# Cross-attention and mixture of experts: exponentials, first gate, third x tile, root and loop extras reordered across the engines

### Which function is being tuned?

```python
# x: (4, 512, 512), ctx_1024: (4, 512, 256), 8 experts, hidden 256, top 2
q, k = ctx @ Wq.T + bq, ctx @ Wk.T + bk
attention = softmax(q @ k.T)                       # (4, 512, 512)
x = x + einsum('bln,bmn->blm', layernorm(x), attention)
xt = layernorm(x).reshape(-1, 512)                 # 2048 rows
scores = sigmoid(xt @ gate.T)
sel = top_k(scores + expert_bias, 2)
xb = (xt[token] * score of the pair).astype(bfloat16)      # 4096 pairs
routed = (silu(xb @ w1[e].T) * (xb @ w3[e].T)) @ w2[e].T    # the pair's expert e, in bfloat16
shared = (silu(xt @ shared_w1.T) * (xt @ shared_w3.T)) @ shared_w2.T
out = x + shared + both routed rows of each token
```

### Which lines change?

No operation is added to or taken out of what is computed; only one operation is cut in two. On ScalarE the exponential of each gate moves ahead of work that stood before it: of `x_hi` in round 1, of `x_hi` and the scalings of row tile 3 of batch 0 for the second gate, and of the first shared silu for the last. On TensorE the first gate and its turn come one attention tile later, the last attention tile's first half stands ahead of the transposes of batch B - 2, and the second half of these stands behind two steps of `shared_up`. On VectorE the top 2 of batch 0 moves from the end of round 1 into round 2, the x tile 1 of the last batch goes ahead of the row normalisation of batch B - 2, the last top 2 goes ahead of the first shared product, and two pieces of the routed loop go to other tiles, the split of sw2 as two halves. On GpSimd the root of the last batch's variance is taken between the sends of batch 1.

```diff
--- before.py
+++ after.py
@@ -485,8 +485,9 @@
             send_rows(0, 3, T)
             rstds(2, stat2, stat2_ready, var2, var2_made, rstd2, rstd2_ready)
             scale_rows(1)
-            send_rows(1)
+            send_rows(1, 0, 3)
             rstds(3, stat2, stat2_ready, var2, var2_made, rstd2, rstd2_ready)
+            send_rows(1, 3, T)
             pool.wait_ge(swlo_ready, NC)
             load_experts(4, 6)
             pool.wait_ge(proj_done, 2 * B)
@@ -630,13 +631,14 @@
                 shift_x(j, 2, T)
                 if j == B - 2:
                     w_hi()
+                x_hi(j + 1, 1, T - 1)
                 if 1 <= j < B - 2:
                     gate_exp(j - 1)
-                x_hi(j + 1, 1, T - 1)
             p_out(B - 1, 0, T)
-            scale_rows(0, 2, T)
+            scale_rows(0, 2, 3)
+            gate_exp(B - 3)
             x_hi(B - 1, T - 1, T)
-            gate_exp(B - 3)
+            scale_rows(0, 3, T)
             shift_x(B - 1, 0, T)
             scale_rows(B - 3, 0, T)
             x_out(B - 2, 0, T)
@@ -664,9 +666,8 @@
                 act.wait_ge(sw2_in, 16)
                 nc.scalar.activation(sw2h_sb[:, :, :], sw2_sb[:, :, :], ACT.Copy).then_inc(sw2hi_ready, 1)
 
-            shared_silu(0, 1)
             gate_exp(B - 1)
-            shared_silu(1, 2)
+            shared_silu(0, 2)
             scale_rows(B - 1, 0, T)
             shared_hi(0, 2)
             for n in range(2, SH_FIRST - 1):
@@ -872,6 +873,8 @@
                     ln1_end(0)
                 if j >= 1:
                     x1(j - 1, 2, 3)
+                if j == 2:
+                    top2(0)
                 p_out(j, 2, T)
                 if j >= 1:
                     x1(j - 1, 3, T)
@@ -895,8 +898,6 @@
                 if j + 2 < B:
                     ln1_stats(j + 2, 0, T)
                     ln1_end(j + 2)
-                if 1 <= j < B - 2:
-                    top2(j - 1)
             x1(B - 2, 2, 3)
             w_lo(0, 2)
             p_out(B - 1, 0, T)
@@ -905,8 +906,8 @@
             top2(B - 3)
             x1(B - 1, 0, 1)
             positions(B - 3)
+            x1(B - 1, 1, 2)
             ln2(B - 2)
-            x1(B - 1, 1, 2)
             x_out(B - 2, 0, 2)
             x1(B - 1, 2, 3)
             x_out(B - 2, 2, T)
@@ -932,8 +933,8 @@
                 nc.vector.tensor_tensor(shl_sb[n // HC][:, n % HC, :], sg_sb[n % 2],
                                         shh_sb[:, n // HC, n % HC, :].bitcast(F32), ALU.subtract).then_inc(sh_ready, 1)
 
+            top2(B - 1)
             shared_gate(0, 1)
-            top2(B - 1)
             positions(B - 1)
             shared_gate(1, 2)
             step(nc.vector.tensor_scalar(count_i[:, :], count_f[:, :], float(P - 1), None, ALU.add))
@@ -1005,11 +1006,12 @@
                     dve.wait_ge(sg_ready, SH_FIRST + 1)
                     nc.vector.tensor_tensor(sg_sb[SH_FIRST % 2], sg_sb[SH_FIRST % 2], SU[SH_FIRST][1][:, :],
                                             ALU.mult).then_inc(product_ready, 1)
-                if i == 7:
+                if i == 9:
                     shared_lo(SH_FIRST)
-                if i == RING + 6:
+                if i in (RING + 9, RING + 13):
+                    m = (i - RING - 9) // 4
                     dve.wait_ge(sw2hi_ready, 1)
-                    nc.vector.tensor_tensor(sw2l_sb[:, :, :], sw2_sb[:, :, :], sw2h_sb[:, :, :].bitcast(F32),
+                    nc.vector.tensor_tensor(sw2l_sb[:, m, :], sw2_sb[:, m, :], sw2h_sb[:, m, :].bitcast(F32),
                                             ALU.subtract).then_inc(sw2lo_ready, 1)
 
             last = HC * B - 1
@@ -1167,13 +1169,13 @@
                 if j >= 1:
                     x_transpose(j - 1, 2, T)
                 attend(j, 1, NC // 2, NC)
+                attend(j, 2)
                 if j == 1:
                     gate(0)
-                attend(j, 2)
+                p_transpose(j + 1, 0, 2 if j + 2 < B else T)
+                attend(j, 3)
                 if j == 1:
                     gate_turn(0)
-                p_transpose(j + 1, 0, 2 if j + 2 < B else T)
-                attend(j, 3)
 
 
             gate(B - 3)
@@ -1184,9 +1186,8 @@
             attend(B - 1, 1, half=1)
             ranks(B - 3)
             attend(B - 1, 2)
+            attend(B - 1, 3, 0, 2)
             x_transpose(B - 2, 0, 2)
-            attend(B - 1, 3, 0, 2)
-            x_transpose(B - 2, 2, T)
             attend(B - 1, 3, 2, NC)
 
 
@@ -1213,7 +1214,7 @@
 
                 b, t = divmod(g, T)
                 if g == 0:
-                    pe.wait_ge(sw2lo_ready, 1)
+                    pe.wait_ge(sw2lo_ready, HC)
                 if t == 0:
                     pe.wait_ge(sh_ready, HC * (b + 1))
                 if g == 6:
@@ -1235,12 +1236,14 @@
                                           start=False, stop=(k == 1 or g not in BOTH))
                 mm.then_inc(sd_done, 1)
 
-            shared_up(0, 0, 3)
+            shared_up(0, 0, 2)
+            x_transpose(B - 2, 2, T)
+            shared_up(0, 2, 5)
             gate(B - 2)
-            shared_up(0, 3, 4)
+            shared_up(0, 5, 6)
             gate_turn(B - 2)
             x_transpose(B - 1, 0, 2)
-            shared_up(0, 4, 2 * NC)
+            shared_up(0, 6, 2 * NC)
             ranks(B - 2)
             shared_up(1, 0, 2)
             x_transpose(B - 1, 2, T)
```

### What does the profiler show before the change?

How to read it: one execution, slowest core, us unless ns; L and a number is a source line. 1 busy time by engine, 2 the same in 40 slices (tenths; PEclk the granted TensorE clock), 3 DMA queues, 4 the chain that set the end, 5 groups by cost and what they waited for, 6 DMA issues and landing times.

```text
span 250.4 us, 4047 instructions
## 1 busy us (share of the span) xinstructions
PE 235.7 (94%) x1134; PEld 151.8 (61%) x1143; DVE 168.6 (67%) x440; ACT 113.7 (45%) x217; POOL 135.5 (54%) x175
## 2 busy tenths in 40 slices
PE   8899999989999978998799989989999999999894
PEld 3356866647578676766488776534445445786572
DVE  0277898996799699958167725367776766222995
ACT  2387625842489676224973222354544454210000
POOL 3059872964087888794797700066666767710000
PEclk9999999999999999999999999999999999999999
DMA  4990992697039111339449935979979972019997
GB/s 126 328 346 16 319 288 96 197 271 121 0 90 224 71 56 56 111 84 191 135 109 187 341 84 89 169 150 188 186 154 163 191 156 78 24 22 290 356 405 270
DMA packets 52100, 42.19 MB, mean 169 GB/s; under 512 B 30318, under 2 KB 42095, under 8 KB 52080
## 3 DMA queue, kind: packets, MB, share of 16 engines
q1 hardware_dynamic: 35824, 26.70, 37.6%
q0 software_dynamic: 9808, 14.95, 26.5%
q10 hardware_dynamic: 6448, 0.29, 2.7%
HBM read 29.14 MB, written 14.88 MB: 176 GB/s over the span
## 4 chain that ended last, share of the span: by engine, by line
PE 43%; POOL 18%; DVE 12%; issue 12%; DMA 5%; ACT 5%; ACTq 1%; SPq 1%; POOLq 1%; DVEq 0%
POOL pairs_y L509 8%; POOL rows_x L441 6%; PE bank L1205 4%; PE bank L1038 4%; PE bank L1207 4%; PE bank L1206 4%; PE bank L1265 3%; PE bank L1050 3%; DMA w_sb<-pairs_y 2%; PE bank L1128 2%; PE bank L1130 2%; PE bank L1129 2%; DVE xn_sb L841 2%; DVE negmax L745 2%; POOL xtl_sb L451 2%
## 5 line engine op out<-in xcount | busy, mean ns | idle before, releaser
L509 POOL DMA_INDIRECT pairs_y<-ye_sb,dest_i x39 | 38.4, 984 | 38.6 <-DVE dest_i L976 28.2
L1265 PE MATMUL bank<-w_sb,xs_sb 128*128 x151 | 39.2, 380 | 0.9 <-issue 0.7
L441 POOL DMA_INDIRECT rows_x<-xs_sb,slot_i x32 | 32.7, 1023 | 10.1 <-issue 8.9
L1128 PE MATMUL bank<-ptl_sb,xth_sb 128*128 128x512 f32 (+1 forms) x72 | 28.7, 398 | 0.9 <-DVE x_sb L849 0.9
L981 DVE TENSOR_TENSOR he_sb<-ge_sb,bank 128x256 bf16<-128x256 f32 x39 | 16.4, 421 | 19.2 <-ACT ge_sb L680 18.3
L680 ACT ACTIVATE ge_sb<-bank 128x256 f32<-128x256 f32 x39 | 14.9, 382 | 29.6 <-PE bank L1265 23.3
L1130 PE MATMUL bank<-pth_sb,xtl_sb 128*128 128x512 f32 (+1 forms) x72 | 26.4, 367 | 0.0
L1129 PE MATMUL bank<-pth_sb,xth_sb 128*128 128x512 f32 (+1 forms) x72 | 26.4, 367 | 0.0
L1281 PE MATMUL bank<-w_sb,het_sb 128*128 x76 | 22.9, 381 | 1.8 <-DVE het_sb L986 1.7
L451 POOL TENSOR_TENSOR xtl_sb<-xt_sb,xth_sb 128x512 fp32r<-128x512 f32 x16 | 20.4, 1292 | 4.4 <-ACT xth_sb L588 4.3
L1265 PEld LDWEIGHTS bank<-w_sb,xs_sb 128*128 128x128 bf16 x156 | 13.8, 98 | 10.2 <-issue 1.2
(11 more groups left out here) (198 smaller groups left out, 538.8 us busy)
## 6 DMA issues: line engine op xcount, KB each, us to landing
x_sb<-x_dram SPq DMA_DIRECT2D x4, 1024.0 KB, 9.5
xt_sb<-x_t_dram SPq DMA_DIRECT2D x4, 1024.0 KB, 5.4
w_sb<-w_t_dram POOLq DMA_DIRECT2D x8, 512.0 KB, 8.8
w_sb<-pairs_y SPq DMA_DIRECT2D x16, 256.0 KB, 6.2
out_dram<-x_sb SPq DMA_DIRECT2D x16, 256.0 KB, 4.9
w_sb<-w_t_dram POOLq DMA_DIRECT2D x8, 256.0 KB, 9.5
rows_x<-wqk_sb SPq DMA_DIRECT2D x8, 136.0 KB, 4.9
ctxb_sb<-ctx_t_dram SPq DMA_DIRECT2D x2, 512.0 KB, 8.1
```

The lines of the kernel that those rows point to most:

```text
L441: pool.indirect_dma_start(out=rows_x, out_offset=bass.IndirectOffsetOnAxis(ap=slot_i[:, k, b * T + t:b * T + t + 1], axis=0), in_=rows_sb[ ...
L509: pool.indirect_dma_start(out=pairs_y, out_offset=bass.IndirectOffsetOnAxis(ap=dest_i[:, i:i + 1], axis=0), in_=ye_sb[:, i % YRING, :], in ...
L1128: nc.tensor.matmul(O[t % 2][:, m], xth_sb[:, c, cols], ptl_sb[:, c, m], start=(c == 0), stop=False)
L1265: mm = nc.tensor.matmul(HE[r][:, :], xet_sb[:, i % RING, c, :], w13_sb[:, bass.ds(experts[i], 1), c, :], start=(c == 0), stop=(c == NC - 1))
```

### How fast was the old version?

| | |
|---|---|
| median of 3 runs | 251.53 us (250.87 to 252.27) |
| the profiled execution | 252.09 us, span 250.4 us |
| TensorE busy | 235.7 us, 94% of the span |
| VectorE busy | 168.6 us, 67% |
| GpSimd busy | 135.5 us, 54% |
| ScalarE busy | 113.7 us, 45% |
| granted TensorE clock | full in all slices |
| DMA | 42.19 MB, mean 169 GB/s |

### What was predicted before the run?

TensorE was taken to bound this part. The terms 0.3 + 0.4 + 1.0 + 0.3 = 2.0 us, less 0.4 for the delayed round, gave 1.6 us, so 249.9 us, between 248.4 and 251.7.

### Faster or slower?

New time over old: 0.993, so faster.

| | before | after |
|---|---|---|
| median | 251.33 us, 19 runs | 250.09 us, 19 runs |
| ratio, 95% interval | 1 | 0.993 (0.9909 to 0.9951) |
| the profiled execution | 252.09 us, span 250.4 us | 249.69 us, span 247.9 us |
| TensorE busy | 235.7 us | 234.1 us |
| ScalarE busy | 113.7 us | 111.2 us |

The change makes the kernel faster by 0.7%, which on 251.33 us is 1.76 us (1.2 to 2.3 by the interval). All of the interval lies on the faster side, and the forecast of 249.9 us lies 0.2 us beside the median.

What follows compares the result with a forecast made beforehand.

Steps and rivals of the forecast that it cites:

- The term that was too small: Routed loop: taking the whole sw2 split out of tile 14 spares most of a 0.46 us matmul wait, 0.3 us.
- The term that was too large: Last gate's turn: its 1.0 us stop is kept in full, with only its ranks and shared matmuls behind it.
- The first gates: Batches 0 and 1: first gate's 0.9 us lost, 0.4 off for the delayed round; the 1.4 us stop gives 0.3.
- The rival: Top 2 in mid-round holds up maxima, probabilities and all sends by 2 us and more: 252.5 us; slower had chance 0.14.
- The root and the x tile: Last attention tile: its 0.9 us becomes early work, but batch 2's ranks wait anyway; the earlier root gives perhaps 0.4.

Runs made afterwards that it cites:

- extras, root and x tile: Kernel before with only the loop's low part and sw2 split, the root, and the third x tile with its transposes moved: 250.04 us, ratio 0.9945.

### Why was the prediction right in its sum, with steps that were wrong?

The forecast was 1.6 us faster, 249.9 us; measured were 0.7%, 1.76 us, and 250.09 us. The direction and the size were right, but that they fit so closely is luck: two terms of the sum were mis-sized in opposite directions, up to 1.0 us too much and about 0.7 too little, and a third came near its size by two errors that cancel.

Below, places in two traces are compared with the starts set equal: the execution after reached a place ahead of all that was changed 0.54 us earlier, and that is taken off.

**The main cause.** The largest part of the gain, 1.0 to 1.1 us by the times, comes from the routed loop, where VectorE's split of sw2 into a high and a low part was cut in two and moved from tile 14 into tiles 17 and 21. With this edit alone the kernel took 0.9955 of before (0.993 to 0.998), and with it alone put back 0.997 (0.9946 to 0.9995) against 0.993 for the whole change. In both runs the low part of one shared product moved along, between tiles 7 and 9; the times don't part the two, but in all eight traces the steps from tile 6 to tile 13 agree within 0.03 us wherever that piece stands, so the traces give it nothing there. Before, VectorE did this in tile 14, from its timeline (`ye_sb` is an expert's output, `he_sb` the gated product):

```profile
179.42 0.68 DVE L992 CAST ye_sb<-bank 128x512 bf16<-128x512 f32 x1
180.01 1.22 DVE L1012 TENSOR_TENSOR sw2l_sb<-sw_sb,sw2h_sb 128x1024 fp32r<-128x1024 f32 x1
181.15 0.41 DVE L981 TENSOR_TENSOR he_sb<-ge_sb,bank 128x256 bf16<-128x256 f32 x1
```

and after, where one half stands in an odd tile, which has no `ye_sb` copy of VectorE's:

```profile
181.92 0.28 DVE L987 COPY het_sb<-bank 128x256 bf16<-128x256 bf16 x1
182.12 0.70 DVE L1014 TENSOR_TENSOR sw2l_sb<-sw_sb,sw2h_sb 128x512 fp32r<-128x512 f32 x1
182.99 0.42 DVE L982 TENSOR_TENSOR he_sb<-ge_sb,bank 128x256 bf16<-128x256 f32 x1 [0.16 <-ACT ge_sb L681]
```

Undisturbed, tile follows tile at 1.41 us. Copy, split and product together hold VectorE for 2.1 us between 179.42 and 181.56, and TensorE keeps only two tiles in flight; half a split beside no copy fits. What this costs is read in ScalarE's timeline, between the gate activations of successive tiles. Before:

```profile
180.07 0.38 ACT L680 ACTIVATE ge_sb<-bank 128x256 f32<-128x256 f32 x1 [1.51 <-PE bank L1265]
...
181.48 0.38 ACT L680 ACTIVATE ge_sb<-bank 128x256 f32<-128x256 f32 x1 [0.38 <-PE bank L1265]
...
183.52 0.38 ACT L680 ACTIVATE ge_sb<-bank 128x256 f32<-128x256 f32 x1 [1.66 <-PE bank L1265]
```

After:

```profile
178.35 0.38 ACT L681 ACTIVATE ge_sb<-bank 128x256 f32<-128x256 f32 x1 [1.11 <-PE bank L1268]
...
179.76 0.38 ACT L681 ACTIVATE ge_sb<-bank 128x256 f32<-128x256 f32 x1 [0.38 <-PE bank L1268]
...
181.16 0.38 ACT L681 ACTIVATE ge_sb<-bank 128x256 f32<-128x256 f32 x1 [1.02 <-PE bank L1268]
```

2.04 us against 1.40: 0.64 us saved. The step is 2.04 to 2.16 us in all three traces with the split whole and 1.40 to 1.41 in all five with it halved. From tile 8 to tile 20 the loop took 18.78 us before and 18.51 us in the other two with the split whole, and 17.74 to 17.79 us in the five.

**The term that was too small.** The prediction gave this edit 0.3 us, "most of" a wait of 0.46 us that TensorE had for the transposed product. The wait was only the visible part of the delay: the matmul rows are drawn with modelled ends that overlap, and the beat of the loop, 2.04 us where its neighbours took 1.41, showed 0.64 to 0.76 us. The times say 1.0 to 1.1 us, and what makes up the rest isn't settled: in the trace of before another 0.37 us between tiles 12 and 16 went with a DMA issue of ScalarE, `pair_i`, that took 0.74 us instead of 0.35, but with the split put back whole that delay did not come again, nor in any other trace. The traces alone, then, bear out 0.7 to 0.8 us for the edit itself, and the times 1.0 to 1.1 us with intervals of 0.6 and 0.8 us to each side.

**The term that was too large.** The prediction had the 1.0 us stop at the last gate's turn "kept in full", for nothing but its own ranks and a queue of shared matmuls stood behind it. The stop did go: ScalarE loads one table there instead of three and takes the exponential at 120.81 us instead of 124.15. But with this part alone put back the kernel took 0.9917 of before (0.9889 to 0.9945), no slower than the 0.993 of the whole, and with all the moves of gates, exponentials and top 2s and nothing else it took 0.9985 (0.9957 to 1.0012). What is behind it at the end of that queue is the loop's first tile, whose rows must have been scattered, have landed, and have been read back transposed.

In the profiled execution before, the stop did lie on the path to the end. The chain of work that ended last (start us, us, what) ran through it:

```profile
122.86 1.28 ACT L555
...
124.15 0.59 ACT zc_sb L555
...
124.79 0.41 PE bank L1095 x4
```

After the change that chain no longer touches the last gate. From the root at 107.30 us it runs through GpSimd's queue to the landing of its last send and the first transposed rows:

```profile
107.30 1.05 POOL rstd L395
...
108.55 1.42 POOL rows_x L441
...
141.62 3.63 DMA rows_x<-xs_sb,slot_i
145.40 1.28 SPq L316
146.81 2.69 DMA xs_sb<-rows_x
149.73 1.03 PE bank L1268 x4
```

The stop was not on that path in every execution. With it put back into the changed kernel the chain ran through GpSimd's sends too, and so it did in both traces where the gates stood as before but the edit of the loop was in. GpSimd's timeline after shows why the last sends don't follow the last top 2:

```profile
125.77 0.97 POOL L441 DMA_INDIRECT rows_x<-xs_sb,slot_i  x1 [0.31 <-issue]
126.74 0.83 POOL L386 DMA_DIRECT2D w_sb<-w_t_dram  x1
...
130.16 1.81 POOL L425 TENSOR_SCALAR xs_sb<-xn_sb,topscore 128x512 bf16<-128x512 f32 x2
132.14 1.11 POOL L441 DMA_INDIRECT rows_x<-xs_sb,slot_i  x1 [0.18 <-POOL xs_sb L425]
```

The last topscore was ready at 125.66 us, but GpSimd was still sending batch 2 and then issued weight loads until 129.8. So, with the starts set equal, the last top 2 came 2.22 us earlier, but the scaling of its rows only 0.21 us, and as it took 1.81 us instead of 1.42, the first send came 0.15 us later than before. TensorE stood for 1.19 and 0.42 us before the first two tiles. A stop of 0.59 us for a shared product at 136.14 took some of the lead too.

**The first gates.** TensorE had a stop of 0.9 us at the gate of batch 0 and one of 1.4 us at the gate's turn of batch 1. The prediction gave the first nothing and took off 0.4 us, since the top 2 of batch 0 would push back a row normalisation of VectorE by 1.1 us net, of which 0.7 us were slack; the second it gave 0.3 us, since the ranks of batch 1 wait for VectorE anyway. The sizes came out near: at the transposes of the normalised rows the kernel is 0.18 us behind, at the ranks of batch 1 it is 0.17 us ahead. The working of the first did not hold. The normalisation came only 0.21 us later, because the round's first splits on VectorE, with the top 2 no longer ahead of them, began 1.63 us earlier (62.08 and 59.91 us), and a wait of 1.15 us before the next ones was gone: of the 2.97 us that the top 2 takes between them, 0.2 were left. And there was no slack: the 0.7 us from the start of the normalisation to the transposes is about what the first of its four row tiles takes (2.29 us for all four). Before, TensorE's last attention matmul ended at 72.00 us and the transposes began at 72.02; after, TensorE came 1.06 us earlier and waited 1.27 us, and the transposes began again 0.69 us behind the normalisation, at 71.66 us. So all that the first gate gave was lost at this one stop. The rival, a stop so long that it makes the kernel slower, did not come, because the maxima behind the top 2 began only 0.21 us later (68.93 and 68.60 us).

**The root and the x tile.** For the reciprocal root of the last batch's variance, taken earlier by GpSimd, the prediction gave 0.4 us; for the x tile with its transposes it gave nothing. The lead at the ranks of batch 2 was 0.9 us larger than at those of batch 1. At the last normalisation the lead is 0.37 us (109.30 and 108.39), near what was booked; 0.7 us came from something that the prediction had not seen. VectorE's four row normalisations behind the root ran beside GpSimd's weight loads before,

```profile
109.30 2.63 DVE L841 TENSOR_SCALAR xn_sb<-x_sb,stat,rstd 128x512 f32<-128x512 f32 x4 [2.52 <-POOL rstd L395]
```

```profile
109.22 0.94 POOL L386 DMA_DIRECT2D w_sb<-w_t_dram  x1
```

and beside a send after:

```profile
108.39 1.92 DVE L842 TENSOR_SCALAR xn_sb<-x_sb,stat,rstd 128x512 f32<-128x512 f32 x4 [1.47 <-POOL rstd L395]
```

```profile
108.55 1.42 POOL L441 DMA_INDIRECT rows_x<-xs_sb,slot_i  x1 [0.19 <-issue]
```

With root and x tile put back the four took 2.63 us again and the kernel 0.9941 of before (0.9911 to 0.9971), 0.3 us more than the whole change. How much of the end this part carries stays open: the times hold anything from nothing to 1.2 us, and in the trace with it put back the gate activation of tile 8 came 0.76 us later, which is no more than the traces' own spread at the loop's start, since from the start of the last send to the first transposes 3.4 to 5.7 us passed in different kernels' traces. That the two halves of the change differ is better founded: extras, root and x tile gave 0.9945 (0.9924 to 0.9966), the gate moves 0.9985 (0.9957 to 1.0012), with 1 inside the interval.

### What carries over to other kernels?

A stop of the busiest engine is worth its length only if nothing else is waited for between it and the end; follow the engine to its next meeting with another chain, here the scattered rows of the first tile, and ask what that chain waits for. Slack is not the distance between two starts: take off what the first piece itself needs. In a steady loop read the cost of an extra by the beat, the distance between the same instruction in neighbouring tiles, and not by the wait that the profile draws: 2.04 against 1.40 us said 0.64 where the wait said 0.46. An extra of an engine that carries two tiles in flight belongs in the tile where that engine has least to do, cut so that it fits the beat.

### What did the runs show of the hardware?

VectorE and GpSimd take different times depending on what the other runs beside them. Four row normalisations of 128x512 took 2.63 us in all four traces where GpSimd went from the root straight to its weight loads, and 1.92 us in all four where it went to a send; the send then took 1.42 us instead of 0.97. Likewise a GpSimd scaling of two tiles took 1.42 to 1.43 us alone and 1.70 to 1.89 us where VectorE's small integer steps fell into it, and two of these, alone 0.17 us each, took 0.47 and 0.64 us in the trace after. The Trainium skill, "SBUF — State Buffer", section "Who interferes with whom", says that VectorE in a two-port mode and GpSimd contend for one pair of ports, and that whoever comes first has it for the whole instruction while the other blocks. The traces agree in that both sides pay, at times 0.3 to 0.5 us for an instruction of 0.17 us; they don't show the lock itself.

ScalarE's change between exponential and silu costs a table load of 1.28 us in the row `ACT_TABLE_LOAD`, three times around the last gate before and once after. The Trainium skill, "ScalarE: Activation LUTs", section "What ACT_TABLE_LOAD costs", gives about 1283 ns for it, as measured here, and some 1380 ns of drain on top, which this trace doesn't show: a silu ended at 122.84 us, the load ran from 122.86, and the exponential began at 124.15 us. The 2.5 us less on ScalarE bought no time that can be measured.

The landing of the last scatter is the least steady piece of this kernel: 3.4 to 5.7 us from the start of its last send to the first transposes, with the same sends in every kernel. That spread is larger than any term of the sum. It is not the send's own alone: with the starts set equal the first transposes were issued between 100.87 and 101.39 us in seven of the eight traces, though the last send began between 96.49 and 97.74 us, so a last send that starts some tenths earlier is not seen to bring the loop forward by as much. Why is not shown.
